# Three sparse tiles moved to earlier slots, their products copied one slot sooner, and GpSimd's last scatters spread over its table steps

## What was changed

Three things are changed.

1. The products of tiles whose down lies before unit 15 are copied by ScalarE in the slot of the down, and no longer in the next one. The weight load and the store that hang on the copy's slot move with it.
2. In unit 13 GpSimd issues the first of the four last scatters after the table's second step, the second after the third step, and the other two after the table. Before, three came behind the table and the last behind `negate`.
3. Tiles 0, 1 and 2 are turned in slots (13, 21), (13, 25) and (14, 3), no longer in (13, 23), (14, 0) and (14, 4), and their ups, gates and downs move with them (the down of tile 2 stays in (14, 10), and tile 3 is where it was). The load of the first rows goes from slot 19 to slot 17 of SyncE's order, ahead of `load_neg`.

```diff
-FIRST_LOADS = {13: "ww", 19: "rrr", 20: "w", 21: "rrr", 23: "w", 24: "rrr", 25: "rr"}
+FIRST_LOADS = {13: "ww", 17: "r", 19: "rr", 20: "w", 21: "rrr", 23: "w", 24: "rrr", 25: "rr"}
...
-SPARSE_AT = [(FIRST_SPARSE, 23, 25, 26, 28, 6),
-             (FIRST_SPARSE + 1, 0, 2, 3, 5, 6), (FIRST_SPARSE + 1, 4, 6, 7, 10, 6), (FIRST_SPARSE + 1, 7, 9, 10, 14, 6),
+SPARSE_AT = [(FIRST_SPARSE, 21, 23, 24, 27, 6), (FIRST_SPARSE, 25, 27, 28, 31, 6),
+             (FIRST_SPARSE + 1, 3, 5, 6, 10, 6), (FIRST_SPARSE + 1, 7, 9, 10, 14, 6),
...
-COPY_AT = [next_slot(at) for at in DOWN_AT]
+COPY_AT = [at if at[0] < LATE_UNIT else next_slot(at) for at in DOWN_AT]
...
             def load_rows(i):
...
+                if i == 0:
+                    sp.wait_ge(scattered, 16 * SPARSE * COLS)
...
             def table():
...
                 nc.gpsimd.tensor_scalar(short_of[:, :], tiles_of[0:1, :], -1.0, float(MOST), ALU.mult, ALU.add).then_inc(short_ready, 1)
+                scatter(SPARSE, [0])
...
                                         ALU.mult).then_inc(short_ready, 1)
+                scatter(SPARSE, [1])
...
                         if tail and q == 1 and b == SPARSE and s == S_SCATTER:
                             table()
-                        if tail and q == 1 and b <= SPARSE and s == S_SCATTER:
-                            scatter(b, range(COLS - LAST_SCATTERS if b == SPARSE else COLS))
+                            scatter(b, range(2, COLS))
+                        if tail and q == 1 and b < SPARSE and s == S_SCATTER:
+                            scatter(b, range(COLS))
                             add_prior(b)
...
                             negate(*following(b, q))
-                            if tail and q == 1 and b == SPARSE:
-                                scatter(b, range(COLS - LAST_SCATTERS, COLS))
```

More of the change, by code:

```diff
@@ L96 @@
              (CHAIN_UNIT, 1, 3, 5, 12, 4), (CHAIN_UNIT, 3, 9, 10, 16, 3), (CHAIN_UNIT, 9, 15, 17, 19, 2), (CHAIN_UNIT, 15, 18, 20, 22, 3)]
-LAST_SCATTERS = 1
 LATE_SCORES = 3
@@ L598, in sparse_slot @@
                             continue
-                        if i == 0:
-                            sp.wait_ge(scattered, 16 * SPARSE * COLS)
                         load_rows(i)
@@ L744, in add_prior @@
             def add_prior(b):
-                if b == SPARSE:
-                    return
                 pool.wait_ge(hots_ready, b)
```

## What the kernel has to compute

```python
x = x + tanh(g_xattn) * attention(layernorm(x), ctx, ctx, mask)
h = einsum('td,eid->tei', layernorm(x), w1)          # 8 experts, 2*256 rows each
y = h[..., 256:] * silu(h[..., :256])
x = x + tanh(g_ffn) * einsum('tei,ehi,te->th', y, w2, combine)   # combine: two entries a token
```

## Where the time went without the edit

| | us |
|---|---|
| median of 3 runs | 437.29 |
| lowest and highest of them | 435.4 and 443.55 |
| the profiled execution | 433.57 |
| its span (first to last instruction) | 431.8 |
| TensorE busy in it | 404.4 (94%) |
| VectorE busy | 321.3 (74%) |
| ScalarE busy | 273.4 (63%) |
| GpSimd busy | 120.2 (28%) |

### Its profile

The page is one execution under the profiler, slowest core; times in us unless marked ns, Lnnn a source line. Parts: engine busy times, 40 slices in busy tenths (PEclk is TensorE's granted clock), DMA queues, the critical chain, the costliest instruction groups (busy, mean ns, idle before and its releaser), DMA issues.

```text
span 431.8 us, 10162 instructions
## 1 busy us (share of the span) xinstructions
PE 404.4 (94%) x3745; PEld 234.2 (54%) x3747; DVE 321.3 (74%) x693; ACT 273.4 (63%) x575; POOL 120.2 (28%) x266
## 2 busy tenths in 40 slices
PE   7887899999999999999999999999998987999995
PEld 3425445555554555555555555555544655777884
DVE  3990887677677899888889988888997662433785
ACT  3304666676676777777776777777775656656333
POOL 4716753436333015000001510000124000000275
PEclk9999999999999999999999999999999999999998
DMA  8967846449566732405142331405133445446122
GB/s 292 162 159 145 205 137 131 162 93 333 149 176 236 194 68 59 90 11 103 24 91 56 71 83 21 100 7 108 42 61 109 119 126 148 133 129 184 32 54 63
DMA packets 31806, 50.37 MB, mean 117 GB/s; under 512 B 3612, under 2 KB 20188, under 8 KB 31756
## 3 DMA queue, kind: packets, MB, share of 16 engines
q1 hardware_dynamic: 29684, 47.53, 43.2%
q0 software_dynamic: 768, 1.57, 1.2%
q10 hardware_dynamic: 1304, 0.59, 0.6%
HBM read 36.00 MB, written 13.44 MB: 114 GB/s over the span
## 4 chain that ended last, share of the span: by engine, by line
PE 75%; DVE 10%; DMA 5%; issue 4%; POOL 2%; ACT 2%; SPq 2%; DVEq 0%; POOLq 0%
PE banks L1506 21%; PE banks L1481 20%; PE banks L1463 16%; PE banks L1561 4%; DVE chunk_max L1080 4%; DVE chunk_max L1062 3%; PE banks L1583 3%; DMA queries<-neg_rows 3%; PE banks L1571 2%; PE banks L1355 2%; PE banks L1591 2%; PE banks L1349 1%; ACT probs L925 1%; DMA probs<-x 1%; PE banks L1645 1%
## 5 line engine op out<-in xcount | busy, mean ns | idle before, releaser
L1080 DVE TENSOR_REDUCE chunk_max<-banks 128x1 f32<-128x512 f32 (+1 forms) x390 | 238.7, 664 | 61.3 <-PE banks L1463 60.4
L925 ACT ACTIVATE probs<-banks 128x512 f32<-128x512 f32 x384 | 210.4, 601 | 75.3 <-PE banks L1481 74.6
L1481 PE MATMUL banks<-queries,keys 75*128 75x256 bf16 (+1 forms) x832 | 157.6, 273 | 2.4 <-DMA queries<-neg_rows 1.7
L1463 PE MATMUL banks<-keys,queries 72*128 72x512 bf16 x480 | 144.5, 334 | 1.3 <-DVE chunk_max L1080 1.0
L1481 PEld LDWEIGHTS banks<-queries,keys 75*128 75x128 bf16 (+1 forms) x832 | 72.1, 100 | 73.9 <-DVE chunk_max L1080 15.1
L1506 PE MATMUL banks<-probs,value_t 128*9 128x256 f32 x1536 | 97.5, 380 | 0.0
L1506 PEld LDWEIGHTS banks<-probs,value_t 128*9 128x9 f32 x1536 | 34.6, 90 | 44.6 <-ACT probs L925 11.8
L1463 PEld LDWEIGHTS banks<-keys,queries 72*128 72x128 bf16 x480 | 42.2, 96 | 13.9 <-DVE chunk_max L1080 4.2
L664 POOL COPY value_t<-values 128x384 f32<-128x384 f32 x16 | 8.0, 502 | 109.8 <-PE banks L1506 106.9
L1264 DVE SCALAR_TENSOR_TENSOR late<-late,banks 128x256 f32<-128x256 f32 x35 | 14.6, 417 | 19.6 <-ACT late L949 18.9
L949 ACT ACTIVATE late<-banks 128x256 f32<-128x256 f32 x35 | 13.4, 384 | 22.5 <-PE banks L1561 11.8
(11 more groups left out here) (178 smaller groups left out, 360.4 us busy)
## 6 DMA issues: line engine op xcount, KB each, us to landing
keys<-k_parts SPq DMA_DIRECT2D x48, 300.2 KB
keys<-w SPq DMA_DIRECT2D x19, 384.0 KB, 3.3
slot_x<-ctx_in SPq DMA_DIRECT2D x5, 704.0 KB, 4.3
ctx_in<-ctxT SPq DMA_DIRECT2D x3, 800.5 KB, 10.4
k_parts<-split SPq DMA_DIRECT2D x6, 400.2 KB, 9.3
k_parts<-late SPq DMA_DIRECT2D x6, 400.2 KB, 7.3
queries<-q_parts SPq DMA_DIRECT2D x16, 144.0 KB
w<-w SPq DMA_DIRECT2D x1, 2048.0 KB, 12.3
```

The source lines that it names most:

```text
L925: nc.scalar.activation(probs[:, s % (HELD * QH), :], ring[ring_bank["scores", n]][:, :], ACT.Exp, scale=SCALE).then_inc(probs_ready, 1)
L1080: nc.vector.reduce_max(dst, src, axis=AX.X).then_inc(chunk_used, 1)
L1463: last = nc.tensor.matmul(dst[:, i * CW[c]:(i + 1) * CW[c]], queries[q][0:ROWS, j, t * P:(t + 1) * P], keys[q][0:ROWS, j, c * BANK:c * BAN ...
L1481: last = nc.tensor.matmul(dst, keys[q][0:KR, j, t * P:t * P + w], queries[q][0:KR, j, :], start=True, stop=not with_mask)
```

## Timing with the edit

The kernel now needs 1.1% less time.

The changed kernel takes 434.16 us in the median of 22 runs (lowest 428.96, highest 582.57), the kernel before 440.47 in 22 runs beside it. The ratio is 0.989, with a 95% interval from 0.9855 to 0.9926: 3.2 to 6.4 us, in the middle 4.8. The ratio of the two medians is 0.986, or 6.3 us. The forecast was a gain of 5.3 and a time of 432.0, within 428.5 to 436.5.

What follows compares the result with a forecast made beforehand. TensorE, busy 94% of the span, was taken as the bound, with the reachable gaps in units 13 and 14. 1.9 + 4.9 - 0.66 - 0.6 - 0.2 = 5.3 us, from 437.29 to 432.0 us, range 428.5 to 436.5.

Steps and rivals of the forecast that it cites:

- Part 2 and the load of the first rows: Unit 13: earlier scatters and rows remove the hole before tile 0's turn, 1.78 + 0.16 = 1.9 us gained.
- the last scatter lands at 325.63 + 2.31: GpSimd, unit 13: the last scatter lands 2.31 us after issue as before, at 327.94, 3.0 us sooner.
- issued the rows 1.22 us after the scatters had landed: SyncE, unit 13: tile 0's rows issued 1.22 us after the landing, at 329.16, and there at 330.93.
- Part 1, the turns' gaps: Unit 14: copying products in their own slot removes five waits of turns, 4.1 + 0.8 = 4.9 us gained.
- The down behind tile 6's turn: Unit 14: tile 5's down waits 1.04 us for turned rows instead of 0.38, giving back 0.66 us.
- SyncE and tile 4's weights: Unit 14: the load, issued 1.05 us sooner, lands at 351.4 but is wanted at 350.8; 0.6 us given back.
- `load_neg` for unit 15: Start of unit 15: rows taken to land at 363.5, wanted at 363.3; 0.2 us given back, at most 0.9.
- the slow bound of 2.73 us: Start of unit 15: `load_neg` rows land at latest 2.73 us after the last issue's end, at 364.2.
- Copies without effect: Rival, unit 14: turns wait for turned rows, not products; only tile 0's hole goes, time 435.4; chance 0.10.
- ScalarE held by its copies: Rival, unit 14: copies wait for downs and delay exponentials, 4.1 us slower, time 441.4; chance 0.08.
- Scatters lengthened beside VectorE: Rival, unit 13: VectorE's table steps slow scatter 0, taking 0.9 us off the gain, time 432.9; chance 0.05.
- SyncE as the pace: Rival, unit 14: never-idle SyncE sets the pace, unit 15 begins at 366.9, gain 1.9, time 435.4; chance 0.17.

Runs made afterwards that it cites:

- e2: The changed kernel with the products' copies put back to the next slot; ratio 0.9985 to the kernel before, stretch 70.38 us.
- e8: As e3, with only tile 1's weights loaded just behind the rows of tile 0; ratio 0.989 (0.981 to 0.997) to the kernel before, stretch 65.78 us.
- e10: As e3, with tiles 0, 1 and 2 back in their old slots; median 435.78 us beside 440.45 before, stretch 65.98 us, no ratio.
- e1: The kernel before with only the products' copies moved into the slot of the down; ratio 0.990 to the kernel before, stretch 69.86 us.
- e7: The kernel before with the products' copies before unit 15 one slot later still; ratio 1.015 to the kernel before, stretch 79.71 us.
- e5: As e3, with the down of tile 5 in slot 23 of unit 14 instead of 22; ratio 0.984 to the kernel before, stretch 66.79 us.
- e3: The changed kernel with five first row loads (tiles 6 to 10) moved later, into unit 14; ratio 0.984 to the kernel before, stretch 65.96 us.
- e9: The changed kernel with five spare matmuls ahead of the wait for tile 4's weights; ratio 0.991 to the kernel before, stretch 67.65 us.
- e0: The changed kernel run once more, unaltered, for a second profile; ratio 0.986 to the kernel before, stretch 70.70 us.
- e6: The kernel before with early copies and later row loads, without parts 2 and 3; ratio 0.9986 to the kernel before, stretch 69.77 us.
- e4: As e3, with weights of tiles 0 and 1 loaded behind the rows; ratio 0.9935 to the kernel before, stretch 71.31 us.

## Afterwards

### Why the prediction was right, point by point

**What bounds the kernel, and where the gain is.** Right. All of it came from TensorE's gaps between (13, 9) and the start of unit 15. It stayed to the end: the rest of the span took as long as before, within 0.2 us.

**Part 2 and the load of the first rows** (forecast 1.9 us). Right in kind, too large in size: 1.29 at the start of unit 14, 1.24 over the stretch in e2, and a wait of 0.70 is left at the turn of tile 0. The order on GpSimd and `passed_short`'s cover held. Two steps failed, in opposite directions. The first is "the last scatter lands at 325.63 + 2.31": it took 4.29. In the twelve profiles whose chain shows this landing it is 2.2 to 2.3 us with no load issued close to it, 2.90 with one (e8), 3.9 to 4.4 with two. The prediction's own numbers had the two weight loads go out at about 325.1 and 326.3, on either side of that scatter, and priced them at nothing. The second is "issued the rows 1.22 us after the scatters had landed", taken over from the kernel before: it is 0.17, since the wait now stands behind the reading of the index. So the landing, 2.0 us longer, made the rows only 0.7 us later than forecast (2.0 less 1.05, less 0.2 for a scatter issued sooner); that the two misses offset each other is luck. The moved tiles (part 3) were priced at nothing, and e10 shows no more.

**Part 1, the turns' gaps** (4.9 us). Right, and shown from both sides: no such wait after and in e1, 3.8 back in e2, 7.5 in e7. The size is shown for the waits; the 0.16 us added to each of the five is worked out and not measured by itself.

**The down behind tile 6's turn** (0.66 given back, a wait of 1.04). Right: 0.93 in the profile, 0.9 in every kernel with the early copies but e5, where that down is moved.

**SyncE and tile 4's weights** (issued 1.05 sooner, 0.6 given back). The right place, mis-sized: issued no sooner, waits of 0.9 and 1.4. The load was forecast 27.9 us after (13, 9) and came after 29.13, 1.24 late. Some 0.7 of it is the first row load, late as said above. The rest is the count of SyncE's time between its first and second row load: 1.9 for `load_neg` on top of a pitch of 1.1 made 3.0, and 331.13 to 334.70 is 3.57. e3 shows what hung on it: with five loads out of the way the wait for weights is gone, and the low clock behind it.

**`load_neg` for unit 15** (0.2 given back, at most 0.9). Not needed: it was issued from 361.70 to 363.6, and TensorE came at 367.49, because it was held up earlier. In e3 and e8, where TensorE came sooner by 3 us and more, there was no wait for it either, though the last issue ended only 1.91 us (365.53 to 367.44) and 1.87 us (362.30 to 364.17) ahead of unit 15. So the slow bound of 2.73 us behind that end does not hold here. No row shows the landing itself. The figure that I had set beside the sum from "DMA: Bandwidth & Descriptors" of the Trainium skill, section "Anatomy of one DMA" (some 2.0 us fixed for a DMA), is given there for GpSimd's path, and these moves are on SyncE's queue; e3 and e8 do not contradict it.

**What I did not have** is TensorE's clock. It was at its lower level for some 3 us in one profile and for twice that in the other, in both from about the end of the wait for weights on. By e9 that cost about 1.6 us in the first. Without it the profile's gain would be about 4.2, an estimate (2.6 + 1.6). The prediction has no term for it.

**The rivals.** Copies without effect: fell with e1 and e2. ScalarE held by its copies: fell; no new wait for exponentials is in the list after, and unit 14 is 3.4 us shorter in e1. Scatters lengthened beside VectorE: fell as a price; they took 1.09, 1.01, 1.09 and 0.97 us, against 1.12, 0.96, 0.96 and 1.05 before. The sentence that I had named from "SBUF — State Buffer" of the Trainium skill, section "Who interferes with whom", has no price that these rows show. SyncE as the pace: this one holds in part, for one wait and for the clock behind it.

**The sum** was 5.3. The timed ratio says 4.8 (3.2 to 6.4); the profiles say 2.6 and 0.9 with their low clocks and 4.0 in e9 with none. So the forecast is within what was measured, and by the profiles without the low clock it was some 1.1 to 1.3 us too good: 0.7 at tile 0, 0.3 at the weights, and 0.4 in a new wait for VectorE's maxima in unit 14 that the prediction did not have, less the 0.2 for `load_neg` that was not needed. In the profile of e0 the wait for weights and the low clock cost more. That the time of 432.0 lies near the measured 434.16 also owes something to where it started: the three runs it was carried over to have a median of 437.29, all 22 one of 440.47.

### What to carry to other kernels

When one engine of a hand-ordered pipeline gains, look at the queue that does not: here SyncE had no hole in a whole unit, and with the early copies and the earlier rows in place a better order of its loads was worth 3.0 us by the profile, the low clock behind its wait included. Such gains don't add up: without parts 2 and 3 the same order was worth nothing (69.86 in e1, 69.77 in e6), and parts 2 and 3 were worth 1.2 us alone (e2), but 3.8 with both the copies and the order in place (e6 to e3). Put the copy that frees a shared bank in the slot of its producer, ahead of the engine's longer work, and check what the next copy in that chain then waits for. And an issue moved by a microsecond can slide in front of someone else's transfer: list what each queue's large loads stand beside, in the old order and in the new, and read the landing times of all transfers of a kind in the trace before, not of the last one alone. Last, let a queue read its addresses ahead of a wait and not behind it: here that was 1.05 us.

### What the runs showed of the hardware

- A scatter's landing depends on loads that another queue issues close to it. It is 2.2 to 2.3 us with none near, 2.90 with one of 384 KB issued 0.7 us ahead (e8), and 3.9 to 4.4 with a second one 0.5 us behind the start of the scatter's issue (each scatter moves 64 KB). In e4 the scatters come as early and as close together without those loads, and the last takes 2.22.
- TensorE's granted clock fell to 0.50 (1.2 GHz) during or within 2 us behind waits of 0.9 to 1.7 us, in units 13 and 14, in six of the thirteen profiles (after, e0, e1, e4, e6 and e7). The waits were for a DMA, twice in e7 for a copy. It did not fall in the profile before, which has a wait of 1.6 us for a DMA too and turns that wait up to 0.97, nor behind the 0.9 us wait of a down for its turned rows that all kernels with the early copies have (but e5). So a wait goes ahead of it but does not settle it. Some 3 us of it cost about 1.6 us in dense work (e1, and the changed kernel against e9).
